# Attention kernel on 8 cores: the output weights' split on GpSimd, one chunk per attention unit, and a new place for its low halves

## The chip, the cores and the metric

The program runs on all 8 NeuronCores of one Trainium2 chip. Each core computes 4 of the 32 sequences; the cores share nothing but the memory that they read. The metric is the device time of the slowest core, in microseconds (us). The engines of a core are called PE (TensorE), DVE (VectorE), ACT (ScalarE), Pool (GpSimd) and SP (SyncE, which only issues DMAs here).

## The reference

Four residual layers on x of shape (32, 32, 512): a LoRA layer picked per sequence, an expert matrix picked per sequence, a dense layer with a LoRA part, and grouped-query attention over a paged cache of 512 keys plus the 32 new ones. All time of interest lies in the last:

```python
x = x + _L0_cond_ref(x, A, B, adapter_ids)         # two small matmuls per sequence
x = x + _L1_cond_ref(x, expert_ids, weight)        # x @ weight[expert].T
x = x + _L2_cond_ref(x, labeler_index, W, lora_A, lora_B_w)
# attention: 32 query heads, 8 key heads, D = 128, 512 cached + 32 new keys
q, k, v = x @ Wq.T, x @ Wk.T, x @ Wv.T             # rmsnorm and rope on q and k
k_all = concat(k_cache[block_table], k); v_all = concat(v_cache[block_table], v)
probs = softmax(where(valid, q @ k_all.T / sqrt(D), -1e30))
x = x + (probs @ v_all) @ Wo.T
```

## The kernel before

Every engine's program is written by hand in raw Bass: the order of the lines in an engine's block is its order of issue, and semaphores (`wait_ge`, `then_inc`) order the engines against each other. An engine that waits holds up all that stands behind it in its own program.

**Stages.** First the three small layers, then the projections: 12 blocks of 512 columns (2 of K, 2 of V, 8 of Q; `NPRO = 12`), then 32 attention units (`UNITS`; unit s is sequence s // 8 and key head s % 8), then the output projection: 8 more weight blocks (`OB`) in 32 chunks of 512 columns, c = 0 to 31, chunk c belonging to block q = c // 4.

**Weights.** SP loads weight block m (m = 0 to 11 for the projections, 12 to 19 for the output) into slot m % 4 of `w_in`, 1 MB each, by one line (L291). Blocks 12 to 15 are held back by a count of finished units: SP waits for `pv_done` 4, 12, 21 and 23 (L282). Block 16 and later wait until the last two chunks of the block four earlier have been split (L290).

**The split.** Products with the output weights and with the scores are made of three products of rounded halves (hi x hi, hi x lo, lo x hi). For output chunk c that takes a cast, `w_hi` = round(`w_in`), and a subtraction, `w_lo` = `w_in` - `w_hi`. The first 8 casts (`AHEAD`) are Pool's (`split_high_ahead`, L330), the others ACT's (L486). Chunks 0 to 7, 15, 23 and 31 are subtracted by Pool and the others by DVE, all by one line (L244). `split_high_ahead(c)` waits at the first chunk of a block for the semaphore of that block's load: chunk 0 for block 12, chunk 4 for block 13 (L329).

**A unit on the engines.** PE, for unit s: `scores(s)`, the turn of the probabilities of unit s - 2, the products with the values of unit s - 3, the turn of the keys of unit s + 2 (L958 to L965). DVE: the low half of the keys of s + 1 (L709), masking and row minimum of s (L673), the multiplication of the exponentials of s - 1 by the inverse of their sum (`normalise`, L685, semaphore `p_normed`), the low half of the output of s - 3 (L691). ACT: the high half of the keys (L451), the copy of the turned probabilities (L469), the high half of the output (L475), the exponentials (L460). Pool: `place_new_keys(s)` (L338 and L339) copies the 32 new keys of the unit behind the 512 cached ones; it waits until `scores(s - 2)` has read that buffer, and `scores(s)` waits for it through `kn_placed` (L888).

**Pool's loop** (L361 to L387): for each unit s from 5 on it places the new keys, then issues a gather of a later sequence's keys or values at a few units (6, 12, 15, 20), and then, at even s from 14 to 28, casts one chunk. At s = 28 to 31 it subtracts two chunks a unit. In the memory, `w_hi` lies where the cached keys of sequence 0 were and `w_lo` where its values were (those of sequence 2 use that place too), so the subtractions wait until unit 23's values are done (L381).

Of the kernel before, what the change touches and what calls it, by code (L numbers as in the profile page):

```python
# [13 lines left out]
F32R = mybir.dt.float32r  # L14
# [9 lines left out]
KC = DM // P  # L24
HD = 128
HALF = HD // 2
HQ, HK = 32, 8
# [7 lines left out]
KB, VB, QB, OB = 2, 2, 8, 8  # L35
NPRO = KB + VB + QB
BW = KC * 512
UNITS = B * HK
WRING = 4
SPLIT_FROM = HK * (B - 1)  # L40
AHEAD = 8
# [36 lines left out]
def build(nc, a, out):  # L78
    with ExitStack() as ctx:
# [3 lines left out]
        def sem(name):  # L83
            return ctx.enter_context(nc.semaphore(name))
# [29 lines left out]
        at = [-(-nc.sbuf_base // 32) * 32]  # L114

        def place(name, shape, dt=F32):
            t = nc.alloc_sbuf_tensor_at(name, [P] + shape, dt, offset=at[0])
            size = mybir.dt.size(dt)
            for n in shape:
                size *= n  # L120
            at[0] += -(-size // 32) * 32
            return t
# [20 lines left out]
        caches_end = at[0]  # L143
# [4 lines left out]
        low, low4 = place("low", [T]), place("low4", [T])  # L148
        k_buf = [keys[0], keys[1], keys[2], keys[1]]
        at[0] = first  # L150
        w_hi, w_lo = place("w_hi", [2, BW], F32R), place("w_lo", [2, BW], F32R)
        assert at[0] <= second
        at[0] = second
        w_exp = place("w_exp", [B, KC, DM])
        assert at[0] <= caches_end
# [38 lines left out]
        v_padded, pr_padded, mask_done, kn_lo_done, kn_placed, kt_done = (  # L194
            sem("v_padded"), sem("pr_padded"), sem("mask_done"), sem("kn_lo_done"), sem("kn_placed"), sem("kt_done"))
        q_lo_done, k_hi_done, k_lo_done = sem("q_lo_done"), sem("k_hi_done"), sem("k_lo_done")
        s_done, max_done, exp_done, sums_inverted, p_normed, p_turned = (
            sem("s_done"), sem("max_done"), sem("exp_done"), sem("sums_inverted"), sem("p_normed"), sem("p_turned"))
        pt_copied, pv_done, o_hi_done, o_lo_done = (
            sem("pt_copied"), sem("pv_done"), sem("o_hi_done"), sem("o_lo_done"))  # L200
        w_hi_pool, w_hi_done, w_lo_pool, w_lo_dve, y_done, y_copied = (
            sem("w_hi_pool"), sem("w_hi_done"), sem("w_lo_pool"), sem("w_lo_dve"), sem("y_done"), sem("y_copied"))
# [6 lines left out]
        def chunk(c):  # L209
            return slice(512 * c, 512 * (c + 1))  # L210

        def seq(b):
            return slice(S * b, S * (b + 1))
# [23 lines left out]
        def split_w_low(eng, ops, c, done):  # L237

            q, part = c // KC, c % KC
            if c < AHEAD:  # L240
                eng.wait_ge(w_hi_pool, c + 1)
            else:
                eng.wait_ge(w_hi_done, c - AHEAD + 1)
            ops.tensor_tensor(w_lo[:, q % 2, chunk(part)], w_in[:, (NPRO + q) % WRING, chunk(part)],  # L244
                              w_hi[:, q % 2, chunk(part)].bitcast(F32), ALU.subtract).then_inc(done, 1)

        def add_halves(ops, n):

            c4, s4 = heads(r_cos[:, n % 2]), heads(r_sin[:, n % 2])
            ops.tensor_tensor(c4[:, :, 0:HALF], c4[:, :, 0:HALF], s4[:, :, HALF:HD], ALU.add)  # L250
            ops.tensor_tensor(c4[:, :, HALF:HD], c4[:, :, HALF:HD], s4[:, :, 0:HALF], ALU.add).then_inc(summed, 1)
# [50 lines left out]
        @block.gpsimd  # L302
        def _(pool):
            def gather(dst, table, rows, done):
                pool.indirect_dma_start(dst, None, table, bass.IndirectOffsetOnAxis(rows, 0)).then_inc(done, 16)  # L305

            nc.gpsimd.iota(positions[:], pattern=[[1, VCH], [VCH, P]], base=0, channel_multiplier=0).then_inc(numbered, 1)
            pool.wait_ge(idx_ready, 1)

            for h, (kcs, table) in enumerate(((slice(0, KC - 1), "l1_w"), (slice(KC - 1, KC), "l1_w_last"))):  # L310
                for b in range(B):
                    gather(w_exp[:, b, kcs].rearrange("p k n -> p (k n)"), a[table], e_idx[:, b:b + 1], exp_in[h])
            nc.gpsimd.memset(v_buf[0][:, VCH], 0.0).then_inc(v_padded, 1)
            pool.wait_ge(idx_ready, 2)

            def gather_keys(b):
                gather(k_buf[b][:].rearrange("p c n -> p (c n)"), a["k_rows"], kv_idx[:, b:b + 1], k_in[b])

            def gather_values(b):
                gather(v_buf[b % 2][:, 0:VCH].rearrange("p c n -> p (c n)"), a["v_rows"], kv_idx[:, b:b + 1], v_in[b])  # L320

            def split_high_ahead(c):

                q, part = c // KC, c % KC
                if c == 0:

                    pool.wait_ge(kt_done, HK)
                if part == 0:
                    pool.wait_ge(w_ready[q], 16 * (NPRO // WRING + 1))  # L329
                nc.gpsimd.tensor_copy(w_hi[:, q % 2, chunk(part)], w_in[:, (NPRO + q) % WRING, chunk(part)]).then_inc(w_hi_pool, 1)  # L330

            def place_new_keys(s):

                b, k = s // HK, s % HK
                if s >= 2:

                    pool.wait_ge(s_done, s - 1)
                nc.gpsimd.tensor_copy(k_hi[:, s % 2, L:KEYS], kn_hi[:, k, seq(b)])  # L338
                nc.gpsimd.tensor_copy(k_lo[:, s % 2, L:KEYS], kn_lo[:, k, seq(b)]).then_inc(kn_placed, 1)  # L339


            pool.wait_ge(l1_done, 1)
            nc.gpsimd.memset(v_buf[1][:, VCH], 0.0).then_inc(v_padded, 1)

            pool.wait_ge(w_ready[0], 32)
            gather_keys(0)
            pool.wait_ge(kn_lo_done, KB)
            place_new_keys(0)
            place_new_keys(1)
            for n in range(4, KB + QB):  # L350
                pool.wait_ge(roped, n + 1)
                add_halves(nc.gpsimd, n)
                if n == 6:
                    gather_values(0)
                elif n == 8:
                    place_new_keys(2)
            place_new_keys(3)
            gather_keys(1)
            place_new_keys(4)
            gather_values(1)  # L360
            for s in range(5, UNITS):  # L361
                place_new_keys(s)
                if s == 6:
                    pool.wait_ge(rn_done, KB + QB)
                    gather_keys(2)
                elif s == HK + 4:

                    pool.wait_ge(pv_done, HK)
                    gather_values(2)
                elif s == 2 * HK - 1:  # L370

                    pool.wait_ge(kt_done, 2 * HK)
                    gather_keys(3)
                elif s == 2 * HK + 4:
                    pool.wait_ge(pv_done, 2 * HK)
                    gather_values(3)
                if s % 2 == 0 and HK + 5 <= s < HK + 5 + 2 * AHEAD:
                    split_high_ahead((s - HK - 5) // 2)
                if s == SPLIT_FROM + 4:

                    pool.wait_ge(pv_done, SPLIT_FROM)  # L381
                if s > SPLIT_FROM + 3:
                    for c in range(2 * (s - SPLIT_FROM - 4), 2 * (s - SPLIT_FROM - 4) + 2):
                        split_w_low(pool, nc.gpsimd, c, w_lo_pool)
            for c in range(2 * (UNITS - SPLIT_FROM - 4), OB * KC):
                if on_pool[c]:
                    split_w_low(pool, nc.gpsimd, c, w_lo_pool)  # L387

# [655 lines left out]
```

## Time and profile before

| | us |
|---|---|
| three runs | 209.96, 210.95, 211.22; median 210.95 |
| the profiled execution | 212.42 |
| its slowest core (core 3), first to last instruction | 210.6 |
| the eight cores | 204.7 to 210.6 |

| engine, core 3 | busy us | share |
|---|---|---|
| PE | 185.0 | 88% |
| DVE | 128.7 | 61% |
| ACT | 115.3 | 55% |
| Pool | 58.8 | 28% |

The profile counts from the first instruction of each core. A row of its timeline gives the start in us, the length in us, the engine, the line of the kernel, the operation, what it writes and reads, how many of it were merged, and in brackets the idle time of the engine before it and what ended that. "granted clock" is the share of full speed that TensorE had: 1.00 is 2.4 GHz and 0.50 is 1.2 GHz.

### The profile page before, as it was taken

To read this page: it belongs to the slowest core of one execution; us is meant where nothing else is said; L and a number is where in the kernel's file an instruction comes from. 1 tells how busy PE (TensorE), PEld (TensorE's weight loads), DVE (VectorE), ACT (ScalarE), POOL (GpSimd) and SP (SyncE) were. 2 spreads that over 40 slices of the span, in tenths; PEclk is the share of its full clock that TensorE was granted. 3 is DMA by queue.
4 is the path that set the end of the run, shared out by engine and by line. 5 is a ranking of instruction groups with operands and counts; after the bars stand their busy time and mean duration, and the time that the engine had idled before them with its cause. 6 is when DMAs were issued, how large, how long until landed. Compare 5 with 4: busy or idle time off the path is not lost.

```text
span 210.6 us, 3456 instructions; the slowest of 8 cores (204.7 to 210.6 us)
## 1 busy us (share of the span) xinstructions
PE 185.0 (88%) x1156; PEld 151.1 (72%) x1156; DVE 128.7 (61%) x340; ACT 115.3 (55%) x307; POOL 58.8 (28%) x118
## 2 busy tenths in 40 slices
PE   2620989999949999949999999999999899999994
PEld 2520276445414446639899999999999899999993
DVE  1050041560890699988887577877777988337780
ACT  2015010523641467776776777777777576547761
POOL 3770010020012153344201323215211894002220
PEclk9999999999995999999999999999999999999999
DMA  5999999999999725505999874965605524403701
GB/s 89 300 312 330 252 260 314 316 288 339 323 351 316 219 101 180 221 2 202 274 288 324 335 236 190 313 266 156 271 5 201 199 73 160 171 0 118 280 0 50
DMA packets 6624, 45.41 MB, mean 216 GB/s; under 512 B 944, under 2 KB 1456, under 8 KB 2896
## 3 DMA queue, kind: packets, MB, share of 16 engines
q1 hardware_dynamic: 4416, 24.13, 35.8%
q0 software_dynamic: 2048, 20.97, 30.0%
q8 instruction: 9, 0.15, 0.3%
q10 hardware_dynamic: 144, 0.10, 0.2%
q14 instruction: 7, 0.06, 0.1%
HBM read 44.41 MB, written 0.26 MB: 212 GB/s over the span
## 4 chain that ended last, share of the span: by engine, by line
PE 73%; DMA 14%; DVE 4%; ACT 3%; issue 3%; POOL 1%; SPq 1%; ACTq 0%; DVEq 0%
PE ps L770 59%; PE ps L911 8%; DMA w_in<-in_l_w 6%; DMA w_exp<-in_l_w,e_idx 6%; PE ps L883 5%; PE ps L864 2%; DMA ids<-in_ids 1%; POOL w_exp L305 1%; DVE sm L673 1%; DVE pr L685 1%; ACT k_hi L451 1%; ACT sq_out L422 1%; DVE k_lo L709 1%; SPq L274 1%; ACT pr L460 0%
## 5 line engine op out<-in xcount | busy, mean ns | idle before, releaser
L770 PE MATMUL ps<-w_in,x_t 128*128 128x512 f32 x96 | 45.9, 623 | 3.0 <-DMA w_in<-in_l_w 3.0
L770 PE MATMUL ps<-pt,v_buf 128*128 128x128 f32 x320 | 41.0, 275 | 0.0
L770 PEld LDWEIGHTS ps<-pt,v_buf 128*128 128x128 f32 x320 | 38.2, 192 | 0.2 <-issue 0.2
L770 PEld LDWEIGHTS ps<-w_in,x_t 128*128 128x128 f32 x96 | 18.2, 200 | 22.2 <-issue 18.3
L709 DVE TENSOR_TENSOR k_lo<-ps,k_hi 128x512 fp32r<-128x512 f32 x32 | 22.1, 690 | 16.5 <-ACT k_hi L451 15.1
L469 ACT COPY pt<-ps 128x640 f32<-128x640 f32 x32 | 22.1, 692 | 11.8 <-PE ps L911 11.6
L422 ACT ACTIVATE sq_out<-ps 128x128 f32<-128x128 f32 x40 | 11.1, 278 | 24.4 <-PE ps L770 23.5
L460 ACT ACTIVATE pr<-sm,sm_min 128x544 f32<-128x544 f32 x32 | 24.1, 752 | 0.4 <-DVE sm_min L673 0.4
L770 PE MATMUL ps<-k_hi,qo_hi 128*128 128x288 f32 x64 | 21.7, 340 | 2.8 <-DVE k_lo L709 2.8
L911 PE MATMUL ps<-consts_sb,pr 128*128 128x128 f32 x160 | 22.9, 274 | 0.5 <-DVE pr L685 0.5
L673 DVE CUSTOM_DVE_ANT_0 sm<-ps,mask 128x544 f32<-128x544 f32 x32 | 22.9, 715 | 0.5 <-issue 0.5
L244 POOL TENSOR_TENSOR w_lo<-w_in,w_hi 128x512 fp32r<-128x512 f32 x11 | 15.1, 1391 | 25.8 <-ACT w_hi L486 25.0
L338 POOL CAST k_hi<-kn_hi 128x32 fp32r<-128x32 f32 x32 | 7.0, 218 | 54.0 <-PE ps L770 41.2
L685 DVE TENSOR_SCALAR pr<-pr,row_inv 128x544 f32<-128x544 f32 x32 | 19.7, 615 | 1.1
L911 PEld LDWEIGHTS ps<-consts_sb,pr 128*128 128x128 f32 x160 | 18.1, 140 | 1.4 <-DVE pr L685 0.9
L883 PE MATMUL ps<-consts_sb,k_buf 128*128 128x128 f32 x128 | 19.1, 273 | 0.0
L451 ACT CAST k_hi<-ps 128x512 fp32r<-128x512 f32 x32 | 18.4, 574 | 1.0 <-PE ps L883 1.0
L770 PE MATMUL ps<-k_lo,qo_hi 128*128 128x288 f32 x64 | 18.5, 289 | 0.0
L770 PE MATMUL ps<-k_hi,qo_lo 128*128 128x288 f32 x64 | 18.4, 287 | 0.0
L475 ACT CAST qo_hi<-ps 128x128 fp32r<-128x128 f32 x32 | 8.5, 266 | 15.1 <-PE ps L770 15.1
L244 DVE TENSOR_TENSOR w_lo<-w_in,w_hi 128x512 fp32r<-128x512 f32 x21 | 13.3, 693 | 3.6 <-ACT w_hi L486 3.6
L883 PEld LDWEIGHTS ps<-consts_sb,k_buf 128*128 128x128 f32 x128 | 15.0, 141 | 0.6 <-issue 0.5
(98 smaller groups left out, 303.0 us busy)
## 6 DMA issues: line engine op xcount, KB each, us to landing
w_in<-in_l_w SPq DMA_DIRECT2D x20, 1024.0 KB, 10.1
w<-in_l_w SPq DMA_DIRECT2D x1, 1024.0 KB, 8.0
v_buf<-v_tok SPq DMA_DIRECT2D x4, 128.0 KB, 7.3
w2a<-in_l_a SPq DMA_DIRECT2D x1, 320.0 KB
x_t<-in_x_t SPq DMA_DIRECT2D x1, 256.0 KB
w0b<-in_l_b SPq DMA_DIRECT2D x1, 256.0 KB
w0a<-in_l_a SPq DMA_DIRECT2D x1, 256.0 KB
out<-r_out SPq DMA_DIRECT2D x2, 128.0 KB, 1.8
```

What stands on the lines that cost most here:

```text
L244: ops.tensor_tensor(w_lo[:, q % 2, chunk(part)], w_in[:, (NPRO + q) % WRING, chunk(part)], w_hi[:, q % 2, chunk(part)].bitcast(F32), ALU.s ...
L422: nc.scalar.activation(sq_out[:], ps[:, PROJ[m], tile(h)], ACT.Square, accum_out=stat[:, n % 2, SQ, h:h + 1]).then_inc(sq_done, 1)
L451: nc.scalar.copy(k_hi[:, s % 2, 0:L], ps[:, KT_BANK[s]]).then_inc(k_hi_done, 1)
L460: nc.scalar.activation(pr[:, s % 2, 0:KEYS], sm[:, s % 2], ACT.Exp, bias=sm_min[:, s % 2:s % 2 + 1], scale=-1.0, accum_out=row_sum[:, s % ...
L469: nc.scalar.copy(pt[:, s % 2], ps[:, PT_A:PT_B + 1].rearrange("p b n -> p (b n)")[:, 0:KPAD]).then_inc(pt_copied, 1)
L475: nc.scalar.copy(unit(qo_hi, s), ps[:, O_BANK, 0:P]).then_inc(o_hi_done, 1)
L673: nc.vector.tensor_tensor_reduce(out=sm[:, p], in0=ps[:, 0:2].rearrange("p b n -> p (b n)")[:, SC:SC + KEYS], in1=mask[:, b % 2], scale=-S ...
L685: nc.vector.tensor_scalar(pr[:, p, 0:KEYS], pr[:, p, 0:KEYS], row_inv[:, p:p + 1], None, ALU.mult).then_inc(p_normed, 1)
L709: nc.vector.tensor_tensor(k_lo[:, s % 2, 0:L], ps[:, KT_BANK[s]], k_hi[:, s % 2, 0:L].bitcast(F32), ALU.subtract).then_inc(k_lo_done, 1)
L770: return nc.tensor.matmul(o, lhsT, rhs, start=start, stop=stop)
L883: ins = nc.tensor.transpose(ps[:, KT_BANK[s], tile(c)], k_buf[b][:, c, tile(k)], ident)
L911: ins = nc.tensor.transpose(o, pr[:, s % 2, tile(c)], ident)
```

## The change

Three edits. `w_lo` gets the place where the keys of sequence 2 were. The casts of chunks 0 to 7 stand at s = 13 to 20, one a unit, ahead of `place_new_keys(s)` instead of behind it, each after a wait for `p_normed` s - 3, that is for the multiplication of unit s - 4. The subtractions of chunks 0 to 7 stand at s = 24 to 31, one a unit, ahead of `place_new_keys(s)` and with the same wait; the first also waits until the keys of sequence 2 have all been turned. SP's program is as it was.

```diff
         at[0] = first
-        w_hi, w_lo = place("w_hi", [2, BW], F32R), place("w_lo", [2, BW], F32R)
+        w_hi = place("w_hi", [2, BW], F32R)
         assert at[0] <= second
+        at[0] = caches_end
+
+        w_lo = place("w_lo", [2, BW], F32R)
         at[0] = second
...
             for s in range(5, UNITS):
+                if HK + 5 <= s < HK + 5 + AHEAD:
+
+                    pool.wait_ge(p_normed, s - 3)
+                    split_high_ahead(s - HK - 5)
+                elif s >= SPLIT_FROM:
+                    if s == SPLIT_FROM:
+
+                        pool.wait_ge(kt_done, SPLIT_FROM)
+                    pool.wait_ge(p_normed, s - 3)
+                    split_w_low(pool, nc.gpsimd, s - SPLIT_FROM, w_lo_pool)
                 place_new_keys(s)
                 if s == 6:
...
-                if s % 2 == 0 and HK + 5 <= s < HK + 5 + 2 * AHEAD:
-                    split_high_ahead((s - HK - 5) // 2)
-                if s == SPLIT_FROM + 4:
-
-                    pool.wait_ge(pv_done, SPLIT_FROM)
-                if s > SPLIT_FROM + 3:
-                    for c in range(2 * (s - SPLIT_FROM - 4), 2 * (s - SPLIT_FROM - 4) + 2):
-                        split_w_low(pool, nc.gpsimd, c, w_lo_pool)
-            for c in range(2 * (UNITS - SPLIT_FROM - 4), OB * KC):
+            for c in range(AHEAD, OB * KC):
                 if on_pool[c]:
                     split_w_low(pool, nc.gpsimd, c, w_lo_pool)
```

Here `HK` is 8, `AHEAD` 8, `SPLIT_FROM` 24, `KC` 4.

## Rows read from the trace of the kernel before

**Rows 1.** Spans and mean granted clocks of two of the eight cores.
```profile
core 1: 208.2 us, clock 0.992
core 3: 210.6 us, clock 0.984
```

**Rows 2.** The page's chain that ended last, by engine (core 3).
```profile
PE 73%; DMA 14%; DVE 4%; ACT 3%; issue 3%; POOL 1%; SPq 1%; ACTq 0%; DVEq 0%
```

**Rows 3.** PE's timeline: the first score product of units 16, 17, 26, 27, 28, 30.
```profile
133.45 0.38 PE L770 MATMUL ps<-k_hi,qo_hi 128*128 128x288 f32 x1
...
136.31 0.38 PE L770 MATMUL ps<-k_hi,qo_hi 128*128 128x288 f32 x1
...
161.98 0.38 PE L770 MATMUL ps<-k_hi,qo_hi 128*128 128x288 f32 x1
...
164.84 0.38 PE L770 MATMUL ps<-k_hi,qo_hi 128*128 128x288 f32 x1
...
168.45 0.38 PE L770 MATMUL ps<-k_hi,qo_hi 128*128 128x288 f32 x1
...
174.39 0.38 PE L770 MATMUL ps<-k_hi,qo_hi 128*128 128x288 f32 x1
```

**Rows 4.** DVE's timeline: multiplications of units 24 and 25, a key subtraction.
```profile
161.93 0.50 DVE L685 TENSOR_SCALAR pr<-pr,row_inv 128x544 f32<-128x544 f32 x1
...
164.78 1.53 DVE L685 TENSOR_SCALAR pr<-pr,row_inv 128x544 f32<-128x544 f32 x1
...
166.44 0.68 DVE L709 TENSOR_TENSOR k_lo<-ps,k_hi 128x512 fp32r<-128x512 f32 x1
```

**Rows 5.** Pool's timeline, units 12 to 28.
```profile
119.27 1.19 POOL L305 DMA_INDIRECT v_buf<-in_v_rows,kv_idx  x1 [1.51 <-PE ps L770]
...
131.66 0.21 POOL L338 CAST k_hi<-kn_hi 128x32 fp32r<-128x32 f32 x1 [1.53 <-PE ps L770]
...
146.24 0.61 POOL L330 CAST w_hi<-w_in 128x512 fp32r<-128x512 f32 x1
...
164.73 2.72 POOL L244 TENSOR_TENSOR w_lo<-w_in,w_hi 128x512 fp32r<-128x512 f32 x2 [0.76 <-PE ps L770]
```

**Rows 6.** SP's timeline: the issues of weight blocks 12 and 13.
```profile
106.72 0.33 SPq L291 DMA_DIRECT2D w_in<-in_l_w  x1
...
130.44 0.33 SPq L291 DMA_DIRECT2D w_in<-in_l_w  x1
```

**Rows 7.** Issue to landing (last number, us), block 13: cores 3, 1, 5.
```profile
w_in<-in_l_w SPq DMA_DIRECT2D x1, 1024.0 KB, 11.4
w_in<-in_l_w SPq DMA_DIRECT2D x1, 1024.0 KB, 12.2
w_in<-in_l_w SPq DMA_DIRECT2D x1, 1024.0 KB, 8.8
```

**Rows 8.** The same of block 12 on core 6, block 15 on core 3.
```profile
w_in<-in_l_w SPq DMA_DIRECT2D x1, 1024.0 KB, 14.9
w_in<-in_l_w SPq DMA_DIRECT2D x1, 1024.0 KB, 5.4
```

**Rows 9.** PE's timeline: two early waits for DMAs, and the block ahead.
```profile
20.73 5.56 PE L770 MATMUL ps<-w_exp,x_t 128*32 128x512 f32 x32 [8.83 <-DMA w_exp<-in_l_w,e_idx]
...
57.98 1.88 PE L770 MATMUL ps<-w_in,x_t 128*128 128x512 f32 x4
62.89 3.78 PE L770 MATMUL ps<-w_in,x_t 128*128 128x512 f32 x4 [3.03 <-DMA w_in<-in_l_w]
```

**Rows 10.** Stretches of cores 3, 3, 4: busy per engine, granted clock third last.
```profile
21.00:26.00 5.00, 5.00 (x32) 1.16 (x24) 0.00 (x0) 0.00 (x0) 0.00 (x0) 1.00 0.94 260
...
62.00:64.00 2.00, 1.11 (x2) 0.59 (x3) 1.41 (x4) 0.03 (x1) 0.51 (x1) 0.55 1.01 320
...
68.00:70.00 2.00, 2.00 (x5) 0.83 (x4) 1.66 (x5) 0.15 (x1) 0.00 (x0) 0.74 0.92 311
...
66.00:68.00 2.00, 2.00 (x7) 1.36 (x6) 0.00 (x0) 0.09 (x1) 0.24 (x1) 0.52 0.99 328
```

## The prediction, made before the changed kernel was run

> **What bounds the kernel now.** I read the spans of the cores first: core 3 is the slowest at 210.6 us, core 1, for one, takes 208.2 [rows 1]. Then the chain that ended last: 73% of it is PE, 14% are DMAs [rows 2]. The DMAs belong to the early layers; from the attention units to the end the chain is PE, apart from one place. So I went to PE's timeline. A unit begins with its score products, and from unit 16 (133.45) to unit 26 (161.98) ten units take 28.53 us, 2.853 a unit, with PE never idle [rows 3]. Any idle time put between two units there is paid in full. Any idle time taken away is won in full, because the output products behind the units also run without a gap.
>
> The one place where PE is held is units 27 to 30: from 164.84 to 174.39 three units take 9.55 us [rows 3], which is 9.55 - 3 x 2.853 = 0.99 us more than three undisturbed ones; 0.76 of it is lost between units 27 and 28 (3.61 us). The other engines' timelines say why. A multiplication of exponentials on DVE takes 0.50 us, but that of unit 25 took 1.53 [rows 4], while Pool subtracted (two chunks in 2.72 us from 164.73 on [rows 5]). The key subtraction on DVE, which reads PSUM, took 0.68 us beside the same Pool work [rows 4]. So Pool's large operations hurt the multiplication and only that.
>
> **The gain.** One subtraction a unit, begun when a multiplication ends, is clear of the next one: the multiplication of unit 24 starts at 161.93 and takes 0.50, the next starts at 164.78, 2.35 us later [rows 4], and one subtraction is 2.72 / 2 = 1.36 us [rows 5]. Eight casts of 0.61 us [rows 5] fit more easily. So the 0.99 us comes back. Between 0.7 (the last two units stay as they are) and 1.2 I take 1.0 us.
>
> The Trainium skill, page "SBUF — State Buffer", section "SBUF: two separate sides", states that DVE and GpSimd have a port pair in common that one of them holds for a whole instruction while the other waits. By that rule a multiplication that starts under a subtraction waits for its end; the stretched ones agree, and the estimate by it is the same 1.0 us as long as the pace holds.
>
> New `w_lo` place: same size, same engines, no cost. The three later subtractions (chunks 15, 23, 31) are untouched. Blocks 16 and 17 are released some units earlier, since chunks 3 and 7 are split earlier. PE has no wait in the output products now, so that wins nothing.
>
> **The loss.** Casts move from every second unit (14 to 28) to every unit (13 to 20), and ahead of `place_new_keys(s)`. So the cast of chunk 4 moves from unit 22 to unit 17. That cast waits for weight block 13 (L329), and SP's program is unchanged: it issues block 13 when unit 11 is finished, at 130.44 [rows 6]. It lands 11.4 us later on core 3 [rows 7], at 141.84, behind a gather of keys that shares the DMA engines. Before, the cast ran at 146.24 [rows 5] and found it there. Now Pool arrives after the multiplication of unit 13, at about 131.0 (161.93 + 0.50 less eleven units of 2.853), and waits. Queued behind it on Pool are the two key copies of unit 17. PE waits for them at `scores(17)`, due at 136.31 [rows 3]. After the landing come the cast, 0.61, the two key copies, 0.21 each, [rows 5], and a few hundredths for semaphores: PE starts at about 142.9. The idle time is 142.9 - 136.31 = 6.6 us. In general it is the landing time less 4.8 (5.87 from issue to due, less some 1.07 of Pool's work).
>
> Nothing wins it back: the next unit's PE work is as long as any, and DVE and ACT were waiting too. By the slowest and the fastest landing of the eight cores, 12.2 and 8.8 [rows 7], the idle time is 7.4 and 4.0. Core 3 has the longest span and nearly the slowest landing, so it would stay last: 210.6 + 6.6, against 208.2 + 7.4 = 215.6 on core 1. Another execution pairs slow cores and slow landings anew. I take 6.2, between the middle of the two ends, 5.7, and core 3's 6.6.
>
> Chunk 0, now at unit 13, waits for block 12 the same way. It is issued at 106.72 [rows 6], and unit 13 is due at 136.31 - 4 x 2.853 = 124.9: a landing of 17.1 us (18.2 less 1.07) would do, and the slowest that the trace gives, on core 6, is 14.9 [rows 8]. Pool is busy with the gather at unit 12 until 120.46 anyway [rows 5]. I cost it at nothing; 3 us more of landing would cost up to 1 us.
>
> **The clock.** PE waited 3.03 us for a weight block in the projections [rows 9]. In the stretch 62 to 64 the granted clock is 0.55, and it is back to 1.00 only within 68 to 70 (mean 0.74, so low until about 69.0) [rows 10]. The four products behind the wait took 3.78 us against 1.88 before it [rows 9]. Low for 6.15 us after the restart at 62.89, at half speed, costs 3.1 us. On core 4 the low spell ends at 67.9 (0.52 in 66 to 68 [rows 10]) and lasted some 3.4 us, a cost of 1.7. A wait twice as long should bring the same fall, from 2.4 to 1.2 GHz. Here it falls long before PE restarts, as on core 3 more than on core 4; I take the middle, 2.4 us, with 1.7 and 3.1 as ends. One row speaks against it: after an idle of 8.83 us [rows 9] the granted clock reads 1.00 [rows 10], though those products look slow. So the fall is likely, not sure.
>
> The Trainium skill, page "TensorE: Matmul & The Clock Gate", Part 1, states that an idle array drops to half rate and gets the full rate back only after being busy. By that rule the sum below holds with its clock term; by the row at 1.00 alone it would be 2.4 us less.
>
> **Sum.** -1.0 + 6.2 + 2.4 = +7.6 us. The profiled execution took 212.42 us, 1.8 more than its slowest core's span and 1.47 above the median of the runs, 210.95. It would become 220.0. On the median of the runs this gives 210.95 + 7.6 = 218.55; I predict 218.5 us.
>
> **Rivals.**
>
> Stall without a fall of the clock: 6.2 - 1.0 = +5.2, 216.1 us. For it speaks the row at 1.00, against it every low spell behind the projections' wait. Chance 0.10.
>
> No slower than before: block 13 lands before it is due. The place is Pool's wait at unit 17, the price the whole stall, and it decides at a landing of 4.8 us from the issue. The nearest row is block 15, alone on the DMA engines, with 5.4 [rows 8]; that leaves 0.6 of idle, too short for the clock, and with the gain 210.95 - 0.4 = 210.5 us. With no idle at all it is 209.9. Against it speaks that the gather of keys is issued at the same unit as before and keeps the engines full. Chance 0.06.
>
> The pace fails: Pool's operations still fall on multiplications, each subtraction costing up to the 0.75 us or so that the worst unit loses now (the first two subtractions took most of the 0.99). Eight of them are 6 us, on top of the stall: 224 us. After the stall the casts of chunks 5 to 7 do run unpaced, since their waits are long met, but a multiplication behind a cast waits at most 0.61 us. Chance of the large form 0.04.
>
> **How the numbers follow.** The main case, stall and low clock, has 0.80 and runs from 210.95 - 1.0 + 4.0 + 1.7 = 215.7 to 210.95 - 0.7 + 7.4 + 3.1 = 220.8. The stall without the clock begins at 210.95 - 1.0 + 4.0 = 214.0. The range is 214.0 to 221.0 us, which leaves out the last two rivals, 0.10, and some 0.05 of the tails. Slower by over 1% (above 213.1, about what a measurement of this kernel can tell from no change) has 0.93, within 1% 0.05. Faster by over 1% would need 2.1 us where the gain is 1.0: 0.02.
>
> **What would show it.** In the changed kernel's profile: one idle stretch of PE of 4 to 8 us at the start of unit 17, ended by Pool's key copy, with Pool waiting for `w_in`'s DMA ahead of a cast; a granted clock near 0.50 for 3 to 6 us behind it; multiplications of 0.50 us from unit 24 on, and 2.85 us a unit there. The forecast is wrong if Pool's cast of chunk 4 does not wait, if PE's idle time there is under 3 us, or if the multiplications stay above 0.50.

## The result, and the profile after

The changed kernel takes 219.71 us (median of four runs, 217.95 to 220.09) against 210.53 for the kernel before on the same chip: a ratio of 1.0392, with a 95% interval of 1.0345 to 1.0438. It was measured twice more beside other experiments: 1.0340 [1.0290, 1.0391] and 1.0353 [1.0285, 1.0422]. The prediction, 218.5 on 210.95, is a ratio of 1.0358, which lies in all three intervals. (Ratios leave out the executions in which the cores of one die ran slower than those of the other, medians don't, and the one profile of e9_gather_behind below is of such an execution.)

Its profiled execution took 219.36 us. The first view is that of the cores; two of the eight rows, the slowest and the fastest core:

```profile
core 0: 217.6 us, clock 0.969
...
core 6: 209.3 us, clock 0.992
```

The slowest span was 210.6 [rows 1] and is 217.6, 7.0 us more. The mean clock of the slowest core was 0.984 and is 0.969. In the chain that ended last, by engine, "issue" has gone from 3% [rows 2] to 5%:

```profile
PE 72%; DMA 13%; issue 5%; DVE 4%; ACT 3%; POOL 1%; ACTq 0%; DVEq 0%
```

Next PE's timeline of core 0, the first score products of units 16 to 20 and of units 25 to 28. The code is a few lines longer, so L770 of before is L775 here.

```profile
131.44 0.38 PE L775 MATMUL ps<-k_hi,qo_hi 128*128 128x288 f32 x1
...
141.47 0.58 PE L775 MATMUL ps<-k_hi,qo_hi 128*128 128x288 f32 x1 [6.92 <-issue]
...
146.87 0.57 PE L775 MATMUL ps<-k_hi,qo_hi 128*128 128x288 f32 x1
...
149.92 0.38 PE L775 MATMUL ps<-k_hi,qo_hi 128*128 128x288 f32 x1
...
152.77 0.38 PE L775 MATMUL ps<-k_hi,qo_hi 128*128 128x288 f32 x1
...
167.04 0.38 PE L775 MATMUL ps<-k_hi,qo_hi 128*128 128x288 f32 x1
169.89 0.38 PE L775 MATMUL ps<-k_hi,qo_hi 128*128 128x288 f32 x1
172.75 0.38 PE L775 MATMUL ps<-k_hi,qo_hi 128*128 128x288 f32 x1
175.60 0.38 PE L775 MATMUL ps<-k_hi,qo_hi 128*128 128x288 f32 x1
```

Three readings. Unit 17 starts 10.03 us after unit 16, where an undisturbed unit takes 2.855: it is 7.18 us late, of which the row prints 6.92 as idle. The next two units take 5.40 and 3.05 us, 2.74 more than two undisturbed ones. And the three units from 167.04 on, 25 to 27, take 8.56 us, three undisturbed ones; in before, where Pool subtracted later, units 27 to 29 took 9.55 [rows 3], and here they take 8.55: 0.99 us less. So core 0 pays 7.18 + 2.74 - 0.99 = 8.9 us between units 16 and 30. It came to unit 16 at 131.44, 2.0 us earlier than the slowest core of before (133.45 [rows 3]); 8.9 - 2.0 is the 7.0 us of the spans within 0.1.

Why unit 17 is late is in Pool's timeline of core 0: the cast of chunk 0, the last copy of unit 16, the cast of chunk 4 with the two key copies of unit 17 behind it, and a subtraction.

```profile
120.81 0.61 POOL L333 CAST w_hi<-w_in 128x512 fp32r<-128x512 f32 x1 [2.39 <-DMA w_in<-in_l_w]
...
127.90 0.21 POOL L342 CAST k_lo<-kn_lo 128x32 fp32r<-128x32 f32 x1
140.45 0.61 POOL L333 CAST w_hi<-w_in 128x512 fp32r<-128x512 f32 x1 [12.33 <-DMA w_in<-in_l_w]
141.00 0.21 POOL L341 CAST k_hi<-kn_hi 128x32 fp32r<-128x32 f32 x1
141.16 0.21 POOL L342 CAST k_lo<-kn_lo 128x32 fp32r<-128x32 f32 x1
...
161.86 1.27 POOL L247 TENSOR_TENSOR w_lo<-w_in,w_hi 128x512 fp32r<-128x512 f32 x1 [1.22 <-DVE pr L690]
```

Pool stood 12.33 us at the cast of chunk 4. The key copies end at 141.37 and PE starts at 141.47. SP had issued block 13 at the place where it always did (SP's timeline):

```profile
128.42 0.33 SPq L294 DMA_DIRECT2D w_in<-in_l_w  x1
```

and it landed 11.9 us later (DMA issues of 125 to 145, last number), beside the gather of keys, which took 12.9:

```profile
w_in<-in_l_w SPq DMA_DIRECT2D x1, 1024.0 KB, 11.9
k_buf<-in_k_rows,kv_idx POOLq DMA_INDIRECT x1, 12.9
```

On all eight cores of this execution the landing takes 9.3 to 11.9 us, and unit 17 is late by that landing less 4.7 (4.56 to 7.18 us). The granted clock of core 0 (stretches of 2 us, third number from the right) falls while PE waits and stays low behind the wait:

```profile
134.00:136.00 2.00, 0.54 (x5) 0.30 (x3) 1.25 (x6) 1.48 (x4) 0.00 (x0) 1.00 1.00 279
136.00:138.00 2.00, 0.00 (x0) 0.00 (x0) 0.34 (x1) 0.00 (x0) 0.00 (x0) 0.76 0.82 254
138.00:140.00 2.00, 0.00 (x0) 0.00 (x0) 0.00 (x0) 0.00 (x0) 0.00 (x0) 0.50 0.44 184
...
146.00:148.00 2.00, 2.00 (x13) 2.00 (x13) 0.37 (x2) 1.48 (x4) 0.00 (x0) 0.68 0.00 0
148.00:150.00 2.00, 2.00 (x21) 2.00 (x19) 1.82 (x5) 0.93 (x3) 0.36 (x2) 1.00 0.00 0
```

From 138 to 146 it is 0.50, that is 1.2 GHz. The same formula on all cores (units 17 and 18 beyond 5.71 us, which is two undisturbed ones) gives a cost of 1.41 to 2.74 us, mean 2.1.

Last, DVE's timeline: multiplications while Pool subtracts. In the stretch of the subtractions each takes 0.50 us; the one of 1.53 [rows 4] is gone.

```profile
164.13 0.50 DVE L690 TENSOR_SCALAR pr<-pr,row_inv 128x544 f32<-128x544 f32 x1
...
166.98 0.50 DVE L690 TENSOR_SCALAR pr<-pr,row_inv 128x544 f32<-128x544 f32 x1
```

### The profile page after: what moved, and what is told of

Same layout as the page of the kernel before. It is cut to its first block, busy times and chain, and to the rows that moved or that the text cites. A ratio compares the mean times of both kernels' runs of the same rounds, so it can differ in the third digit from the quotient of the medians.

```text
span 217.6 us, 3464 instructions; the slowest of 8 cores (209.3 to 217.6 us)
## 1 busy us (share of the span) xinstructions
PE 186.7 (86%) x1156; PEld 153.3 (70%) x1156; DVE 127.3 (59%) x340; ACT 115.3 (53%) x307; POOL 57.5 (26%) x118
## 4 chain that ended last, share of the span: by engine, by line
PE 72%; DMA 13%; issue 5%; DVE 4%; ACT 3%; POOL 1%; ACTq 0%; DVEq 0%
PE ps L775 58%; PE ps L916 7%; DMA w_in<-in_l_w 7%; PE ps L888 5%; DMA w_exp<-in_l_w,e_idx 5%; PE ps L869 2%; POOL w_exp L308 1%; DMA ids<-in_ids 1%; DVE sm L678 1%; DVE k_lo L714 1%; ACT k_hi L456 1%; ACT sq_out L427 1%; ACT pr L465 1%; DVE r_out L656 0%; DVE r_sin L632 0%
## 5 line engine op out<-in xcount | busy, mean ns | idle before, releaser
L775 PE MATMUL ps<-w_in,x_t 128*128 128x512 f32 x96 | 44.9, 612 | 3.7 <-DMA w_in<-in_l_w 3.7
L775 PE MATMUL ps<-pt,v_buf 128*128 128x128 f32 x320 | 42.1, 280 | 0.0
L775 PEld LDWEIGHTS ps<-pt,v_buf 128*128 128x128 f32 x320 | 39.3, 196 | 0.2 <-issue 0.2
L775 PEld LDWEIGHTS ps<-w_in,x_t 128*128 128x128 f32 x96 | 17.6, 193 | 22.3 <-issue 17.8
L775 PE MATMUL ps<-k_hi,qo_hi 128*128 128x288 f32 x64 | 22.3, 348 | 9.9 <-issue 6.9
L247 POOL TENSOR_TENSOR w_lo<-w_in,w_hi 128x512 fp32r<-128x512 f32 x11 | 14.5, 1320 | 38.6 <-ACT w_hi L491 27.8
L775 PEld LDWEIGHTS ps<-k_hi,qo_hi 128*128 128x128 f32 x64 | 12.5, 195 | 11.2 <-issue 7.7
L916 PEld LDWEIGHTS ps<-consts_sb,pr 128*128 128x128 f32 x160 | 18.7, 143 | 0.3 <-DVE pr L690 0.2
L775 PE MATMUL ps<-k_lo,qo_hi 128*128 128x288 f32 x64 | 18.8, 294 | 0.0
L775 PE MATMUL ps<-k_hi,qo_lo 128*128 128x288 f32 x64 | 18.7, 292 | 0.0
L690 DVE TENSOR_SCALAR pr<-pr,row_inv 128x544 f32<-128x544 f32 x32 | 16.7, 523 | 1.1
```

The source lines that it names most:

```text
L690: nc.vector.tensor_scalar(pr[:, p, 0:KEYS], pr[:, p, 0:KEYS], row_inv[:, p:p + 1], None, ALU.mult).then_inc(p_normed, 1)
L775: return nc.tensor.matmul(o, lhsT, rhs, start=start, stop=stop)
L916: ins = nc.tensor.transpose(o, pr[:, s % 2, tile(c)], ident)
```

## The experiments

All are timed against the kernel before, run beside them on the same chip. Diffs are against the changed kernel unless said otherwise.

### What holds PE at unit 17

**e1_cast_late**: the casts of chunks 4 to 7, the ones of block 13, come three units later, at units 20 to 23.

```diff
-                if HK + 5 <= s < HK + 5 + AHEAD:
+                if HK + 5 <= s < HK + 5 + KC or HK + 12 <= s < HK + 12 + KC:
                     pool.wait_ge(p_normed, s - 3)
-                    split_high_ahead(s - HK - 5)
+                    split_high_ahead(s - HK - 5 if s < HK + 12 else s - HK - 8)
```

> The changed kernel, but the casts of chunks 4 to 7 stand at units 20 to 23 instead of 17 to 20, still ahead of the key copies and behind the multiplication. Theory A (the loss is Pool's wait for weight block 13 at unit 17): no idle time of PE at unit 17, the granted clock stays at 1.00 through the units, and the 1.0 us of gain is left: about 209.5 us, 1.0 below before (0.3 to 1.5 below). Theory B (the loss comes from putting large Pool operations ahead of the key copies, or from the wait for the multiplication): the idle time moves with the casts, about 219 us.

Measured: ratio 0.9963 [0.9934, 0.9991], 210.07 us. PE is never idle at units 17 to 23 on any core. Pool's timeline (the cast of chunk 4 and the second key copy of unit 20) and PE's, core 3; unit 20 is the one at 143.42:

```profile
138.93 0.61 POOL L333 CAST w_hi<-w_in 128x512 fp32r<-128x512 f32 x1 [2.65 <-DMA w_in<-in_l_w]
...
139.64 0.21 POOL L342 CAST k_lo<-kn_lo 128x32 fp32r<-128x32 f32 x1
```

```profile
137.70 0.38 PE L775 MATMUL ps<-k_hi,qo_hi 128*128 128x288 f32 x1
...
140.56 0.38 PE L775 MATMUL ps<-k_hi,qo_hi 128*128 128x288 f32 x1
...
143.42 0.38 PE L775 MATMUL ps<-k_hi,qo_hi 128*128 128x288 f32 x1
```

Pool still waits for block 13, 2.65 us here, but its key copies now end, at 139.85, some 3.6 us before PE wants them, and every unit takes 2.86. Three units later the landing has 4.7 + 3 x 2.855 = 13.3 us before it costs anything, and the longest of this execution is 11.6. The whole loss goes with the place of four casts, while their pace (the wait for `p_normed`) and the eight subtractions stay. What is left is faster than before, by 0.8 us.

**e2_load_early**: the casts as in the changed kernel; SP issues block 13 when 8 units are finished instead of 12.

```diff
-                    sp.wait_ge(pv_done, (HK // 2, 2 * HK - 4, SPLIT_FROM - 3, SPLIT_FROM - 1)[m - NPRO])
+                    sp.wait_ge(pv_done, (HK // 2, HK, SPLIT_FROM - 3, SPLIT_FROM - 1)[m - NPRO])
```

> The changed kernel, but SP issues weight block 13 when unit 7 is finished instead of unit 11, some 11.4 us earlier. Theory A: block 13 lands before unit 17 is due (its landing may take up to 15 us beside the gather of values), so there is no idle time there: 209 to 210.5 us. If the earlier load delays the gathers of sequence 2 and 3, PE waits for those instead, at units 16 to 24, and some 1 to 3 us come back: up to 213. Theory B: nothing changes, about 219 us.

Measured: 0.9961 [0.9935, 0.9986], 210.33 us. On five cores the cast of chunk 4 waits for its pace instead of the DMA (Pool's timeline, slowest core):

```profile
128.37 0.62 POOL L333 CAST w_hi<-w_in 128x512 fp32r<-128x512 f32 x1 [0.98 <-DVE pr L690]
```

On the other three (1, 4 and 6) block 13 took 14.6 to 16.0 us to land, beside a gather of values, and Pool still waits 4.31 to 5.67 us for it. PE has no idle time at unit 17 on seven cores and 0.53 us on one, core 4, with the landing of 16.0. The other side of the same wait was moved, with the same gain: what matters is the distance from issue to cast, not the cast.

**e9_gather_behind**: the gather of the keys of sequence 3, which Pool issues at unit 15, is issued at unit 17, behind the cast that waits. Cast and load stay.

```diff
-                elif s == 2 * HK - 1:
+                elif s == 2 * HK + 1:
                     pool.wait_ge(kt_done, 2 * HK)
                     gather_keys(3)
```

> The changed kernel, but the gather of the keys of sequence 3 (2 MB) is issued at unit 17, behind the cast of chunk 4 and the key copies, instead of at unit 15. Block 13 then has the DMA engines nearly to itself when it is issued. Theory A with the share of that gather in the landing: block 13 lands in 5.4 to 7 us instead of 8.8 to 12.2, PE idles 0.6 to 2.2 us, the clock stays up, and the time is 210.5 to 212.5 us. Rival (the landing is long for another reason, such as the gather of values of sequence 2 ahead of it or the other cores' traffic): block 13 lands in 9 to 12 us and the time is about 219 us.

Measured: 1.0014 [0.9975, 1.0052], 213.28 us (before, beside it: 212.31). DMA issues of core 5, and the same load on core 3:

```profile
w_in<-in_l_w SPq DMA_DIRECT2D x1, 1024.0 KB, 4.8
k_buf<-in_k_rows,kv_idx POOLq DMA_INDIRECT x1, 9.1
...
w_in<-in_l_w SPq DMA_DIRECT2D x1, 1024.0 KB, 6.8
```

Without the gather beside it block 13 lands in 4.8 or 4.9 us on cores 4 to 7 and in 5.2 to 6.8 on cores 0 to 3. On cores 4 to 7 PE's rows show no idle time, and unit 17 is 0.05 to 0.15 us late; on core 3, with 6.8, unit 17 starts 2.07 us late, which is 6.8 - 4.7. So the gather made the landing long, and the point at which the wait begins to cost is where the prediction put it, near 4.8 us.

**e6_cast_behind**: the casts stay at units 13 to 20, but behind `place_new_keys(s)` in Pool's program.

```diff
-                if HK + 5 <= s < HK + 5 + AHEAD:
-
-                    pool.wait_ge(p_normed, s - 3)
-                    split_high_ahead(s - HK - 5)
-                elif s >= SPLIT_FROM:
+                if s >= SPLIT_FROM:
...
                 place_new_keys(s)
+                if HK + 5 <= s < HK + 5 + AHEAD:
+
+                    pool.wait_ge(p_normed, s - 3)
+                    split_high_ahead(s - HK - 5)
```

> The changed kernel, but at units 13 to 20 the cast stands behind the key copies of its unit instead of ahead of them. Theory A (what stalls PE are the key copies queued behind the cast that waits): Pool waits as long as before, but the first copies behind it are those of unit 18, due 2.85 us later; PE idles 1.2 to 4.5 us at unit 18 instead of 4 to 7.4 at unit 17, the clock falls on some cores: 2.9 us below the changed kernel or a little more, 214 to 217 us. Rival (the place in the queue does not matter): as slow as the changed kernel.

Measured: 1.0175 [1.0106, 1.0244], 216.32 us; the changed kernel beside it had 219.58. PE's timeline, units 17 to 19 of core 0 and below them of core 5:

```profile
133.77 0.38 PE L775 MATMUL ps<-k_hi,qo_hi 128*128 128x288 f32 x1
...
138.99 0.37 PE L775 MATMUL ps<-k_hi,qo_hi 128*128 128x288 f32 x1 [2.13 <-DVE k_lo L714]
...
141.83 0.38 PE L775 MATMUL ps<-k_hi,qo_hi 128*128 128x288 f32 x1
...
136.20 0.38 PE L775 MATMUL ps<-k_hi,qo_hi 128*128 128x288 f32 x1
...
142.94 0.58 PE L775 MATMUL ps<-k_hi,qo_hi 128*128 128x288 f32 x1 [3.64 <-issue]
...
147.23 0.38 PE L775 MATMUL ps<-k_hi,qo_hi 128*128 128x288 f32 x1
```

Unit 17 is on time; unit 18 is late, on core 5 by 142.94 - 136.20 - 2.855 = 3.9 us with a landing of 11.5, on core 0 by 2.4 with 9.9. That is the landing less 7.5 or 7.6: one unit more of room, as the copies of unit 17 now pass ahead of the cast and those of unit 18 are the first behind it. So it is the order on Pool's queue by which a late load reaches PE. The clock fell on the three cores with an idle row of 3.09 us or more (core 5: the next unit takes 4.29) and stayed at 1.00 on the five with 2.13 or less (core 0: 2.84).

**e4_casts_only**: the kernel before with the casts of the change, but with its own subtractions and its own place of `w_lo`. The diff is against the kernel before.

```diff
             for s in range(5, UNITS):
+                if HK + 5 <= s < HK + 5 + AHEAD:
+                    pool.wait_ge(p_normed, s - 3)
+                    split_high_ahead(s - HK - 5)
                 place_new_keys(s)
...
-                if s % 2 == 0 and HK + 5 <= s < HK + 5 + 2 * AHEAD:
-                    split_high_ahead((s - HK - 5) // 2)
```

> Only the casts moved (one a unit at 13 to 20, paced, ahead of the key copies); the subtractions and the place of their results are as before. Theory A: the whole loss without the gain: 1.0 us above the changed kernel, about 220.7 us, with idle time of PE of 4 to 8 us at unit 17. If the moved subtractions or the new place had a share in the loss, it would lie below the changed kernel instead, under 219.

Measured: 1.0367 [1.0299, 1.0435], 218.96 us. The casts alone bring the loss: PE is idle 3.7 to 6.8 us at unit 17. The second part of what was expected, a time 1 us above the changed kernel's, can't be read from the times: the interval is 1.4 us wide to each side, and the ratio lies among the three of the changed kernel. The timelines of DVE and Pool (core 6) show that the multiplications do stay long there, and three units from 171.02 on take 9.55 us:

```profile
170.96 1.54 DVE L687 TENSOR_SCALAR pr<-pr,row_inv 128x544 f32<-128x544 f32 x1
...
174.05 1.42 DVE L687 TENSOR_SCALAR pr<-pr,row_inv 128x544 f32<-128x544 f32 x1
...
177.43 1.01 DVE L687 TENSOR_SCALAR pr<-pr,row_inv 128x544 f32<-128x544 f32 x1
```

```profile
170.91 2.72 POOL L244 TENSOR_TENSOR w_lo<-w_in,w_hi 128x512 fp32r<-128x512 f32 x2 [1.32 <-PE ps L772]
...
173.90 2.70 POOL L244 TENSOR_TENSOR w_lo<-w_in,w_hi 128x512 fp32r<-128x512 f32 x2
...
176.86 2.71 POOL L244 TENSOR_TENSOR w_lo<-w_in,w_hi 128x512 fp32r<-128x512 f32 x2
```

### Whether the clock is part of the loss

**e5_warm_b**: PE gets work that nobody reads, 48 turns of a 128 x 128 identity, between unit 16 and the wait of unit 17, so that it isn't idle while it waits.

```diff
             for s in range(3, UNITS):
+                if s == 2 * HK + 1:
+                    pe.wait_ge(max_done, s)
+                    for _ in range(48):
+                        mm(ps[:, 0, 0:P], ident, ident, True, True)
                 scores(s)
```

> The changed kernel, and PE turns the identity 48 times (some 5 us) into an unused part of a scores bank ahead of the scores of unit 17, once that bank has been read. The landing of block 13 is as before, so unit 17 starts as late, but TensorE isn't idle meanwhile. Theory A (2.4 us of the loss are the lowered clock): the granted clock stays at 1.00 through unit 18, PE's idle time there shrinks to 0 to 2.5 us, and the time is 1.7 to 3.1 us below the changed kernel, about 217. Rival (the units behind the wait are held by DVE and ACT, so a slow PE costs nothing there): clock at 1.00 and no gain, as slow as the changed kernel.

Measured: 1.0423 [1.0378, 1.0467], 221.53 us. I had mis-sized it. The turns (96 products by the profile) outlast the wait, as PE's timeline of core 7 shows:

```profile
136.09 10.88 PE L775 MATMUL ps<-consts_sb 128*128 128x128 f32 x96
146.73 0.38 PE L775 MATMUL ps<-k_hi,qo_hi 128*128 128x288 f32 x1
...
149.59 0.38 PE L775 MATMUL ps<-k_hi,qo_hi 128*128 128x288 f32 x1
```

Pool's copies were ready at about 142.6 there, so the turns themselves set the time: 10.7 - 1.0 = 9.7 us, measured 0.0423 x 212.31 = 9.0. The clock stayed at 1.00 and the next unit takes 2.86, but the total can't say what that was worth.

**e10_warm20**: the same with 20 turns.

```diff
-                    for _ in range(48):
+                    for _ in range(20):
```

> The changed kernel with 20 turns of the identity on PE ahead of the scores of unit 17 (48 of them, 96 instructions, took 10.7 us and outlasted the wait; 20 take some 4.4 us). Theory A (the lowered clock is a part of the loss): unit 17 starts as late as in the changed kernel, PE idles 0 to 2.6 us behind the turns, the granted clock stays at 1.00 and the next units take 2.85 us; the time is 1.4 to 2.7 us below the changed kernel (that much do the first two units behind the wait take beyond 2.85 us in its trace). Rival (the units behind the wait are held by DVE and ACT): clock at 1.00 and as slow as the changed kernel.

Measured: 1.0271 [1.0220, 1.0323], 217.63 us; the changed kernel beside it 1.0353 [1.0285, 1.0422], 219.52. PE's timeline of core 0:

```profile
132.69 4.63 PE L775 MATMUL ps<-consts_sb 128*128 128x128 f32 x40
139.84 0.37 PE L775 MATMUL ps<-k_hi,qo_hi 128*128 128x288 f32 x1 [2.52 <-issue]
...
142.69 0.38 PE L775 MATMUL ps<-k_hi,qo_hi 128*128 128x288 f32 x1
```

Unit 16 began at 129.75, so unit 17 is 7.24 us late with a landing of 12.0: the wait is all there. But the unit behind it takes 2.85 us instead of 5.40, and the granted clock is 1.00 on all eight cores around the wait. The medians differ by 1.9 us, near the 2.1 that the clock costs on the mean core, but the two intervals overlap by 0.4%, so the size rests on the traces. There the time from unit 16 to the last instruction, mean of eight cores, is 81.9 us with the turns and 84.0, 84.2 and 84.4 in the three profiles of the changed kernel, with unit 17 as late on the mean (5.7 us, against 5.7, 5.7 and 6.2).

### Where the gain comes from

**e3_subs_only**: the change's subtractions and new place, the casts as before. Against the changed kernel:

```diff
-                if HK + 5 <= s < HK + 5 + AHEAD:
-                    pool.wait_ge(p_normed, s - 3)
-                    split_high_ahead(s - HK - 5)
-                elif s >= SPLIT_FROM:
+                if s >= SPLIT_FROM:
...
+                if s % 2 == 0 and HK + 5 <= s < HK + 5 + 2 * AHEAD:
+                    split_high_ahead((s - HK - 5) // 2)
```

> Only the subtractions moved (one a unit at 24 to 31, paced, with the new place of their results); the casts stand as before. Theory A: the gain alone, 0.7 to 1.2 us below before, about 209.5; multiplications of 0.50 us at units 24 to 31. Theory B for the subtractions (they delay the key copies): 2.85 us a unit is exceeded from unit 24 on, and the time is at or above before.

Measured: 0.9974 [0.9943, 1.0004], 210.55 us. All multiplications of the stretch take 0.50 or 0.51 us, and the units 2.86. The time says 0.5 us of gain with an interval from 1.2 us faster to 0.1 slower: it holds the 1.0 of the trace, and by itself doesn't show a gain. The traces do: from unit 16 to the last instruction each core of before takes 77.1 to 77.2 us and each core here 76.2 to 76.3.

**e8_place_only**: the kernel before with nothing but the new place of `w_lo`. Against the kernel before:

```diff
-        w_hi, w_lo = place("w_hi", [2, BW], F32R), place("w_lo", [2, BW], F32R)
+        w_hi = place("w_hi", [2, BW], F32R)
         assert at[0] <= second
+        at[0] = caches_end
+
+        w_lo = place("w_lo", [2, BW], F32R)
```

> The kernel before with only the new place of the low halves; all orders and waits as before. The place costs and wins nothing: within 0.4% of before, units 27 to 30 still 0.99 us longer than three undisturbed ones.

Measured: 0.9989 [0.9961, 1.0017], 211.84 us: no difference. The multiplications are as long as before (DVE's timeline), and on PE the unit that starts at 164.13 takes 3.61 us as before:

```profile
164.08 1.53 DVE L688 TENSOR_SCALAR pr<-pr,row_inv 128x544 f32<-128x544 f32 x1
```

So the place neither costs nor frees anything by itself. By the program's waits it is what lets the subtractions start at unit 24: at the old place they waited for the values of unit 23.

**e7_no_pace**: e1_cast_late without the two waits for `p_normed`.

```diff
-                    pool.wait_ge(p_normed, s - 3)
                     split_high_ahead(s - HK - 5 if s < HK + 12 else s - HK - 8)
...
-                    pool.wait_ge(p_normed, s - 3)
                     split_w_low(pool, nc.gpsimd, s - SPLIT_FROM, w_lo_pool)
```

> The kernel with the late casts (chunks 0 to 3 at units 13 to 16, 4 to 7 at 20 to 23) without the waits for the multiplications; casts and subtractions then start as soon as Pool has placed the keys of the unit before. Theory P (the pace keeps subtractions clear of the multiplications): some multiplications from unit 24 on take over 0.6 us, and 0.3 to 3 us of the gain are lost. Theory N (one subtraction a unit is enough, wherever it starts): multiplications of 0.50 us, since a subtraction begun behind the key copies ends some 0.1 us before the next multiplication; same time as with the pace, 0.4% below before.

Measured: 0.9959 [0.9928, 0.9990], 210.47 us, the same as with the pace. Pool's timeline and DVE's, the only multiplication of the subtractions' stretch that isn't 0.50:

```profile
149.22 1.28 POOL L247 TENSOR_TENSOR w_lo<-w_in,w_hi 128x512 fp32r<-128x512 f32 x1 [1.76 <-PE ps L886]
150.76 1.27 POOL L247 TENSOR_TENSOR w_lo<-w_in,w_hi 128x512 fp32r<-128x512 f32 x1
```

```profile
151.69 0.65 DVE L688 TENSOR_SCALAR pr<-pr,row_inv 128x544 f32<-128x544 f32 x1
```

Without the pace a subtraction starts behind the key copies of the unit before and ends shortly before the next multiplication; the one late pair touches one by 0.15 us. One subtraction a unit is what brings the gain here. The pace adds nothing that these runs can measure.

### The changed kernel again

It was timed again beside e5, e6 and e9, and beside e10, e7 and e8.

> The changed kernel unaltered, beside the other kernels of this set on the same chip: 218 to 220.5 us.

> The changed kernel unaltered, beside the other kernels of this set on the same chip: 3.4 to 4% above before.

Measured: 1.0340 and 1.0353, as told above. The landing of block 13 took 9.5 to 12.0 and 9.7 to 12.3 us, and unit 17 is late by the landing less 4.7 in both.

## Why the prediction was right, and where it was not

**The stall.** Predicted: unit 17 late by the landing of block 13 less 4.8 us. Measured: less 4.7, on every core. The landing was the open number. I took 6.2 us, between the ends 4.0 and 7.4; the eight cores of the profiled execution have 4.6 to 7.2, and the slowest core 7.18; in the third profile two cores, at 7.46 and 7.55, lie beyond my upper end. e1, e2, e4, e6 and e9 show the chain link by link: the load's issue, the gather beside it, the cast, and the copies queued behind it.

**The clock.** Predicted 2.4 us, between 1.7 and 3.1. Measured 2.74 on the slowest core and 1.41 to 2.88 over the three profiles, mean 2.1; eight of the 24 cores are below my lower end. The prediction drew on the Trainium skill, page "TensorE: Matmul & The Clock Gate", Part 1 (an idle array drops to half rate, and is given the full rate back by being busy). The trace agrees: 0.50 while PE waits and until 146 to 148, and with 20 turns in front of the wait 1.00 throughout. The row that spoke against a fall, 1.00 behind an idle of 8.83 us [rows 9, 10], was no guide to this place.

**The gain.** Predicted 1.0 us. The trace gives 0.99 back. The timed kernels that have the gain and not the stall show 0.5 (e3) and 0.8 to 0.9 (e1, e2, e7), each interval holding 1.0; from unit 16 to the last instruction all cores of e1, e3 and e7 are 0.8 to 1.1 us shorter than those of before. The reason that I gave for it, a subtraction begun at the end of a multiplication, was one too many: e7 has the gain without it.

**Block 12 at unit 13.** Costed at nothing. Pool does wait there, 2.39 us on core 0, and PE isn't idle for it.

**The sum.** Predicted 7.6 us more; the three ratios give 7.2 to 8.3. In the first of them the slowest core had nearly everything at once, the longest landing and the longest low clock, 8.9 us, but it was early by 2.0 when it came there. I took the slowest core of before as the slowest of after; in the three profiles it was core 0, core 1 and core 0. So in the first, terms that were each too small for that core met a core that was early. In the second it was the other way round: core 1 lost only 4.99 + 2.70 - 0.99 = 6.7 us and was the slowest because it came to unit 16 late, at 134.32. The agreement to 1 us owes something to luck in this pairing.

**What would show it.** One of the signs looks different: PE's idle row names "issue" where I wrote Pool's key copy. The copy that ends 0.10 us earlier and the experiments name the releaser; that row doesn't. The others are there: Pool waiting ahead of a cast for `w_in`'s DMA, one idle stretch of 4 to 8 us (6.92), a low clock behind it until about 147.3, 5.8 us from the restart (predicted 3 to 6), multiplications of 0.50, units of 2.85.

**The rivals.** A stall without a fall of the clock is what e10 makes by hand, 1.0271 against a forecast of 216.1 / 210.95 = 1.0244 (inside its interval). No loss because the load lands in time is what e9 comes near: its condition, no gather beside the load, didn't hold in the changed kernel. Multiplications hit eight times over didn't occur.

Three kernels beat both: e1_cast_late, e2_load_early and e7_no_pace, at 0.9959 to 0.9963, with intervals wholly below 1. Combining the earlier load with the later casts wasn't tried.

## What to carry to other kernels

When work is moved earlier in an engine's program, first look up when its input is issued and how long that takes beside the transfers of that moment: an operation whose input came with some 10 us to spare can become the one that everything behind it waits for. (In before, block 13 landed at 141.84 and the first key copies behind its cast were due with unit 23, at 133.45 + 7 x 2.853 = 153.4, less the 1.07 us of Pool's work.) Count what stands behind a new wait in the same queue; letting the urgent operation pass ahead of it was worth a whole unit here, and moving the load or the cast a few units was worth everything. And a wait on TensorE costs more than its length when the clock falls in it.

## What the runs showed of the hardware that I had not expected

**The multiplication ends just behind the subtraction.** A multiplication that starts under a subtraction ends 0.22 to 0.23 us behind that subtraction's end, however early it was hit. In e4 the subtractions come in pairs of 2.70 to 2.72 us (1.36 each by halves) from 170.91, 173.90 and 176.86, and the multiplications that start 0.05, 0.15 and 0.57 us into them take 1.54, 1.42 and 1.01. In e7, hit late, it is 0.31. The prediction named the rule of the Trainium skill, page "SBUF — State Buffer", section "SBUF: two separate sides", that one of the two engines holds the port pair for a whole instruction. These rows agree in that no multiplication ends before the subtraction does. They don't agree with a multiplication that waits as a whole: it ends 0.2 to 0.3 us behind the subtraction, and alone it takes 0.50. What the rest of it overlaps with stays open.

**The same load, alone or not.** One 1 MB load took 4.8 to 6.8 us without a gather beside it (e9; 4.8 or 4.9 on four cores), and 9.3 to 12.3 beside one (three profiles of the changed kernel).

**Short waits and the clock.** In e6 idle rows of 1.25 to 2.13 us left the clock at 1.00 and those of 3.09 to 3.99 brought it to 0.50; in e10 it held through 2.52 behind the turns. In the projections of before it held through a wait of 2.33 us on core 0 and fell behind one of 2.15 on core 1. So the length of the idle row alone doesn't decide it.
